# Moving the output matrix, the transposes and the gates of an adaptive-norm block, and one key-sum addition per unit

### What does this kernel compute?

```python
h = _layernorm(x) * (1 + ca) + sa
# attention: Q, K, V = h @ W.T + b ; Q, K = elu(Q) + 1, elu(K) + 1
KV = jnp.einsum('bshd,bshe->bhde', K, V)
K_sum = K.sum(axis=1)
Z = 1.0 / (jnp.einsum('bshd,bhd->bsh', Q, K_sum) + 1e-06)
out = jnp.einsum('bshd,bhde,bsh->bshe', Q, KV, Z).reshape(b, s, E) @ Wo.T + bo
x = x + ga * out
h = _layernorm(x) * (1 + cb) + sb
# experts
gates = _top_k_softmax(cos_scores + route_scores, 2)
h1 = jax.nn.gelu(jnp.einsum('bsd,edh->bseh', h, w1) + b1)
out = jnp.einsum('bse,bsed->bsd', gates, jnp.einsum('bseh,ehd->bsed', h1, w2) + b2)
x = x + gb * out
```

### Which lines change?

The running key sum lies in `hid_g`, where the gated activations lie later, as two 256-wide halves for the two tiles of a unit: GpSimd adds a unit's keys in one instruction of 512, and `sum_k` adds the halves up by two matmuls in one bank. The product of the masked matrix with the output weights, its scaling and its split are a unit later for both batches, and the masking is spread over two steps. The transposes of unit 0 after its second norm go into the last `step_a`, into another bank; the last two key-value products, some of VectorE's small work and the second key sum change places around `step_e(-1)`, and eleven filling matmuls become seven.

The diff, without most of its context ("..." is left-out text; the indent is cut by eight):

```diff
@@ L125, buffers @@
 hid_g = sb("hid_g", [P, 2, 2, 2 * P])
+k_sum = hid_g
...
 mod_of = setup_f[0:B, 4 * E:8 * E].rearrange("b (k e) -> b k e", k=4)
-ga_bo = hid_g[0:B, 0, 0, :]
@@ L170, buffers @@
 v_sb = sb("v_sb", [P, 2, 2, E])
-k_sum = sb("k_sum", [P, B, E])
...
 ksum_row = sb("ksum_row", [P, B, E])
+ga_bo = ksum_row[0:B, 0, :]
@@ L271, helpers @@
+def norm_bank(u):
...
+    return bank[1] if u.nth(0) else bank[0]
@@ L383, GpSimd @@
       .then_inc(const_ready, 1)
-    gp.memset(k_sum[:, :, :], 0.0).then_inc(a_kst, 1)
+    gp.memset(k_sum[:, :, :, :], 0.0).then_inc(a_kst, 1)
@@ L414, GpSimd/add_ksum @@
         b = u.batch()
-        for t in range(2):
...
-            wait(pool, a_fm, u.count(2, t + 1))
-            wait_alone(pool, met_g, a_kst, u.count(2, t + 1))
-            add = gp.tensor_tensor(k_sum[:, b, :], k_sum[:, b, :], k_sb[:, u.h, t, :], ALU.add)
-            add.then_inc(a_kst, 1)
+        wait(pool, a_fm, u.count(2, 2))
+        wait_alone(pool, met_g, a_kst, u.count(1, 1))
+        gp.tensor_tensor(k_sum[:, b, :, :], k_sum[:, b, :, :], k_sb[:, u.h, :, :], ALU.add).then_inc(a_kst, 1)
@@ L529, GpSimd/step_e @@
     def step_e(u):
+        if u.nth(0):
+            lo_e(u, 0)
...
             exp_gates(u.plus(1))
+        if u.nth(0):
+            lo_e(u, 1)
         if u.nth(-1):
+            rstd_e(unit(1))
...
             make_qz(u.plus(4))
-        if u:
+        if u and not u.nth(0):
...
             wait_alone(pool, met_g, e_gTr, u.count(1, 2))
-        if u:
+        if u and not u.nth(0):
@@ L567, GpSimd program @@
     make_qz(unit(2))
-    rstd_e(unit(1))
@@ L650, ScalarE/normalise_e @@
             act.wait_ge(modrow_read, 2)
-        if u.nth(6):
+        if u.nth(7):
@@ L659, ScalarE, new place @@
+    def hi_e(u):
...
+        wait(act, e_tp, u.count(1, 1))
+        if u.nth(1):
+            act.wait_ge(a_v, NU - 1)
+        wait(act, e_f1, u.count(NP, -NP))
+        ac.activation(tr_hi[:, place_e(u), :, :].rearrange("p c n -> p (c n)"), norm_bank(u)[:, :], ACT.Copy)\
+          .then_inc(e_hi, 1)
@@ L668, ScalarE/step_a @@
     def step_a(u):
-        if u.nth(UPB + 3):
+        if u.nth(UPB + 4):
@@ L676, ScalarE/step_a @@
         exp_qk(u, 0)
+        if u.nth(NU - 1):
+            square(unit(0))
+            hi_e(unit(0))
@@ L686, ScalarE/step_a @@
             hi_o(unit(0))
-        if u.nth(NU - 1):
-            square(unit(0))
@@ L709, ScalarE program @@
     normalise(u0.plus(1))
...
-    def hi_e(u):
...
-        wait(act, e_tp, u.count(1, 1))
-        if u.nth(1):
-            act.wait_ge(a_v, NU - 1)
-        wait(act, e_f1, u.count(NP, -NP))
-        ac.activation(tr_hi[:, place_e(u), :, :].rearrange("p c n -> p (c n)"), bank[0][:, :], ACT.Copy)\
-          .then_inc(e_hi, 1)
@@ L750, ScalarE/step_e @@
             hi_hid(u, 0)
+        if u.nth(0):
+            hi_hid(u, 1)
@@ L775, ScalarE/step_e @@
             hi_hid(u, 3)
-        if u.nth(3):
+        if u.nth(4):
...
     pipeline(ac, step_a, 0, 2, UPB)
-    hi_e(u0)
@@ L851, TensorE/step_a @@
             attend(unit(1))
+            tp_e(unit(0))
...
             sum_k(0, bank[0][:, 0:E])
-        if u.nth(UPB + 2):
+        if u.nth(UPB + 3):
@@ L866, TensorE/step_a @@
             attend(unit(0))
+        if u.nth(NU - 1):
+            kv(u.plus(-1))
         v(u)
-        if u.plus(-1):
+        if u.plus(-1) and not u.nth(NU - 1):
@@ L913, TensorE/sum_k @@
-        pe.wait_ge(a_kst, 2 * UPB * (b + 1) + 1)
+        pe.wait_ge(a_kst, UPB * (b + 1) + 1)
         pe.wait_ge(cent_n2_ready, 1)
-        te.matmul(to, ones_f, k_sum[:, b, :], start=True, stop=True).then_inc(f_ksum, 1)
+        for t in range(2):
+            last = te.matmul(to, ones_f, k_sum[:, b, t, :], start=(t == 0), stop=(t == 1))
+        last.then_inc(f_ksum, 1)
...
         if b:
-            pe.wait_ge(e_sq, 12)
+            pe.wait_ge(e_sq, 14)
@@ L955, TensorE/tp_e @@
         wait(pe, e_h, u.count(1, 1))
-        if u.plus(1):
+        if u.plus(1) and not u.nth(0):
             wait(pe, o_x1, u.count(1, 2))
-        transposes(nat[:, 1, :, :], bank[0]).then_inc(e_tp, 1)
+        transposes(nat[:, 1, :, :], norm_bank(u)).then_inc(e_tp, 1)
@@ L980, TensorE/first @@
             pe.wait_ge(w_ready, NU)
+            pe.wait_ge(a_fm, 2 * NU - 1)
@@ L1042, TensorE/step_e @@
             first(u.plus(1), 0)
+            kv(unit(NU - 1))
@@ L1072, TensorE/step_e @@
         if u.nth(-1):
-            fill(bank[6], 11)
-        if u.nth(3):
+            fill(bank[6], 7)
+            sum_k(1, bank[6][:, 0:E])
+        if u.nth(4):
@@ L1081, TensorE/step_e @@
             route(u.plus(2))
-        if u.nth(-1):
-            sum_k(1, bank[6][:, 0:E])
     pipeline(te, step_a, 2, 4, UPB)
-    tp_e(u0)
-    kv(unit(NU - 1))
@@ L1212, VectorE/feature_map @@
             wait(dve, a_kv, u.count(1, -1))
-            wait(dve, a_kst, u.count(2, -1))
+            wait(dve, a_kst, u.count(1, 0))
@@ L1246, VectorE/keep_ksum @@
-    def mask_kv(b):
+    def mask_kv(b, c):
...
         wait(dve, f_m, b)
-        for c in range(NC):
-            for half in HALVES:
-                rows = slice(half, half + 64)
-                last = ve.scalar_tensor_tensor(kv_b[rows, c, :],
-                                               ksum_row[rows, b, c * P + half:c * P + half + 64],
-                                               bv_sb[rows, c:c + 1], kv_acc[rows, b, c, :], ALU.mult, ALU.add)
+        for half in HALVES:
+            rows = slice(half, half + 64)
+            last = ve.scalar_tensor_tensor(kv_b[rows, c, :],
+                                           ksum_row[rows, b, c * P + half:c * P + half + 64],
+                                           bv_sb[rows, c:c + 1], kv_acc[rows, b, c, :], ALU.mult, ALU.add)
...
-        dve.wait_ge(f_step, b + 1)
+        dve.wait_ge(f_step, NC * (b + 1))
@@ L1323, VectorE/lo_e @@
         wait(dve, e_hi, u.count(1, 1))
-        TT(tr_lo[:, h, :, :].rearrange("p c n -> p (c n)"), bank[0][:, :],
+        TT(tr_lo[:, h, :, :].rearrange("p c n -> p (c n)"), norm_bank(u)[:, :],
...
         wait(dve, e_gelu, u.count(NP, p + 1))
+        if u.nth(0) and p == 0:
...
+            dve.wait_ge(f_ksum, B)
@@ L1409, VectorE/step_e @@
             gate(u, 1)
+            keep_ksum(1, bank[6][:, 0:E])
...
             gates_a(u.plus(1))
-        if u.nth(4):
+        if u.nth(-1):
+            stats_e(unit(1))
+            add_kv(unit(NU - 1))
+        if u.nth(5):
@@ L1423, VectorE/step_e @@
             gates_b(u.plus(1))
-        if u.nth(3):
-            place_kv(1)
@@ L1453, VectorE/step_e @@
             lo_hid(u, NP - 1)
-        if u.nth(-1):
-            keep_ksum(1, bank[6][:, 0:E])
         if u.nth(2):
-            mask_kv(1)
+            mask_kv(1, 0)
         if u.nth(3):
+            mask_kv(1, 1)
+            place_kv(1)
+        if u.nth(4):
@@ L1478, VectorE/step_a @@
         if u.nth(NU - 1):
+            lo_e(unit(0))
@@ L1486, VectorE/step_a @@
             ve.memset(kv_m[:, :, :], 0.0)
-            mask_kv(0)
+            mask_kv(0, 0)
+        if u.nth(UPB + 2):
+            mask_kv(0, 1)
             place_kv(0)
-        if u.nth(UPB + 2):
+        if u.nth(UPB + 3):
             scale_m(0, bank[1])
-        if u.nth(UPB + 3):
+        if u.nth(UPB + 4):
             lo_m(0, bank[1])
-        if u.nth(UPB + 4):
@@ L1500, VectorE/step_a @@
             modulate_e(unit(0))
-        if u.nth(NU - 1):
-            stats_e(unit(1))
@@ L1516, VectorE/step_a @@
     add_kv(unit(NU - 2))
-    lo_e(u0)
-    add_kv(unit(NU - 1))
```

### What does the profiler show before the change?

One profiled execution on the slowest core, in us unless ns is written; L12 is line 12 of the kernel. 1 busy time (PEld: TensorE's weight loads), 2 busy tenths in 40 slices (PEclk: granted clock), 3 DMA queues, 4 the chain that ended last, 5 costly groups with the idle time before them and its releaser, 6 DMA issues.

```text
span 365.0 us, 8829 instructions
## 1 busy us (share of the span) xinstructions
PE 348.8 (96%) x2780; PEld 326.2 (89%) x2780; DVE 287.4 (79%) x820; ACT 234.3 (64%) x516; POOL 263.0 (72%) x374
## 2 busy tenths in 40 slices
PE   7999999989999987899999999999999999999995
PEld 7877888878888876889999999999999999999895
DVE  4778777776757779989989898898898988886754
ACT  4486787887877754658466485684674855855541
POOL 3457999978975757787877988889889877655210
PEclk9999999999999999999999999999999999999999
DMA  7942630000000032142131422422324214224211
GB/s 264 331 158 79 210 90 0 2 1 2 0 2 4 1 118 73 46 145 86 63 110 41 144 88 61 135 79 78 108 55 128 87 58 144 89 59 145 97 50 57
DMA packets 23714, 31.79 MB, mean 87 GB/s; under 512 B 2289, under 2 KB 14205, under 8 KB 23681
## 3 DMA queue, kind: packets, MB, share of 16 engines
q1 hardware_dynamic: 23240, 31.34, 27.7%
q10 hardware_dynamic: 440, 0.04, 0.1%
HBM read 27.04 MB, written 4.34 MB: 86 GB/s over the span
## 4 chain that ended last, share of the span: by engine, by line
PE 58%; DVE 11%; POOL 7%; issue 4%; ACT 3%; DVEq 0%; POOLq 0%; ACTq 0%
PE bank L788 17%; PE bank L789 16%; PE bank L790 16%; PE bank L796 3%; DVE hid_g L1335 2%; PE bank L966 2%; DVE gT_f L1391 1%; PE bank L843 1%; POOL hid_pair L500 1%; PE bank L820 1%; PE bank L1007 1%; POOL rstd L389 1%; ACT hid_pair L739 1%; DVE bank L1313 1%; DVE den L1286 1%
## 5 line engine op out<-in xcount | busy, mean ns | idle before, releaser
L732 ACT ACTIVATE bank<-bank,cols_sb 128x256 f32<-128x256 f32 x128 | 51.4, 439 | 44.5 <-PE bank L790 44.3
L788 PE MATMUL bank<-tr_hi,w_hi 128*128 128x256 f32 x256 | 73.4, 287 | 0.7 <-DVE hid_g L1335 0.7
L789 PE MATMUL bank<-tr_lo,w_hi 128*128 128x256 f32 x256 | 72.3, 282 | 0.0
L790 PE MATMUL bank<-tr_hi,w_lo 128*128 128x256 f32 x256 | 72.1, 282 | 0.0
L788 PE MATMUL bank<-w_hi,hid_pair 128*128 128x256 f32 x252 | 70.6, 280 | 0.1
L790 PE MATMUL bank<-w_hi,hid_pair 128*128 128x256 f32 x252 | 70.4, 279 | 0.0
L789 PE MATMUL bank<-w_lo,hid_pair 128*128 128x256 f32 x252 | 70.4, 279 | 0.0
L500 POOL TENSOR_TENSOR hid_pair<-hid_g,hid_pair 128x512 fp32r<-128x512 f32 x42 | 54.3, 1294 | 7.1 <-ACT hid_pair L739 3.3
L788 PEld LDWEIGHTS bank<-tr_hi,w_hi 128*128 128x128 f32 x256 | 48.8, 191 | 1.0 <-DVE hid_g L1335 0.9
L790 PEld LDWEIGHTS bank<-tr_hi,w_lo 128*128 128x128 f32 x256 | 48.8, 191 | 0.0
L789 PEld LDWEIGHTS bank<-tr_lo,w_hi 128*128 128x128 f32 x256 | 48.8, 191 | 0.0
(11 more groups left out here) (161 smaller groups left out, 934.9 us busy)
## 6 DMA issues: line engine op xcount, KB each, us to landing
g_bc<-g_dram SPq DMA_DIRECT2D x64, 256.0 KB, 3.5
x_sb<-in_x SPq DMA_DIRECT2D x16, 256.0 KB, 3.2
out<-x_sb SPq DMA_DIRECT2D x15, 256.0 KB, 2.3
early<-in_wmod SPq DMA_DIRECT2D x3, 512.0 KB, 6.8
q_sb<-in_w SPq DMA_DIRECT2D x2, 512.0 KB, 6.4
q_sb<-in_w SPq DMA_DIRECT2D x1, 1024.0 KB, 9.4
mod_row<-mod_dram SPq DMA_DIRECT2D x1, 1024.0 KB, 6.2
q_sb<-in_wqkvT SPq DMA_DIRECT2D x2, 384.0 KB, 5.2
```

The costliest lines, as they stand in the source:

```text
L732: last = ac.activation(half, half, ACT.Gelu, bias=b1_sb[:, e:e + 1])
L788: te.matmul(out_ap, l_hi, r_hi, start=start, stop=False, skip_group_check=shared)
L789: te.matmul(out_ap, l_hi, r_lo, start=False, stop=False, skip_group_check=shared)
L790: return te.matmul(out_ap, l_lo, r_hi, start=False, stop=stop, skip_group_check=shared)
```

### What were the times without the change?

| | |
|---|---|
| time, median of 3 | 367.12 us (366.62 to 367.13) |
| the profiled execution's time | 367.11 us |
| its span | 365.0 us |
| TensorE matmul (PE) busy | 348.8 us, 96% |
| VectorE (DVE) busy | 287.4 us, 79% |
| GpSimd (POOL) busy | 263.0 us, 72% |
| ScalarE (ACT) busy | 234.3 us, 64% |
| granted TensorE clock | 1.00 throughout |

### Faster or slower?

Change in run time: -0.45%.

The changed kernel takes 365.69 us (median of 8, 365.10 to 366.65) beside 367.12 us for the kernel before: a ratio of 0.9955, 95% interval 0.994 to 0.997. It is faster by 1.1 to 2.2 us, about half of what was forecast. The profiled execution took 366.65 us.

A forecast was written before the change was run, and what follows sets the result against it. TensorE was taken to bound the kernel, busy throughout 220 to 340 us. Terms -1.2, -0.7, -0.7, -0.55 and +1.2 were summed to -2.05; with 1.0 us of waits saved, -3.0 in all: 364.1 us, range 361.3 to 366.2.

The forecast's parts named there:

- The expert product of unit 0 ahead of the last key-value product: Between the stages, at L843: TensorE's 0.7 us wait for the accumulator goes, for -0.7 us.
- The key sum earlier and gating ahead of its copy: Between the stages: key sum before the routing product, gating before the sum's copy; TensorE's wait for gating goes, -0.7 us.
- Four fillers fewer: Four of the eleven filling products on TensorE go, saving 0.55 us of their 1.50 us.
- Masking and matrix product spread and moved: At L924: with half the small VectorE operations and the output-weights product a unit later, TensorE's masked-matrix wait goes, -1.2 us.
- A microsecond of the waits from 135 to 200 saved: Unit 0's gates start earlier, but VectorE's work from 135 to 165 stays; of waits up to 200, only 1.0 us saved.
- Each key sum 0.59 us dearer on TensorE: Each key sum needs two products where one took 0.59 us at most: +1.2 us for both batches.
- GpSimd's addition off the path: GpSimd does one addition of 512 instead of two of 256, in about equal time and off the path.
- the forecast's first sum: Terms for the waits, fillers and key sums, before the 1.0 us of later waits, given as -2.05 us.
- The strongest way to the other side: Unit 8's attention product waits for batch two's later matrix, pushing back VectorE's full stretch: 4 us more, 368.2 us.

### Why was the prediction right in direction and half as large in fact?

The forecast was 3.0 us faster; measured are 1.4 us, 365.69 us against 367.12, ratio 0.9955 (0.994 to 0.997). The time lies in the range of 361.3 to 366.2 us. The main cause of the gain is the moves between the two stages: with them alone the kernel took 365.17 us, 0.9944 of the kernel before. The main cause of its smallness is the output matrix a unit later: in the kernel before, that part alone made it 368.53 us, 1.3 us slower, and with that part alone taken out of the change the time fell to 364.69 us. That the forecast came this near is in part luck, as waits that it had not counted made up for some of what failed.

- *The expert product of unit 0 ahead of the last key-value product hides the 0.7 us wait for the accumulator.* Right: 0.73 us before, none after.
- *The key sum earlier and gating ahead of its copy save 0.7 us.* Right: 0.68 us before, none after. Two more waits there, 0.60 us for the residual addition and 0.15 us for the split of unit 1, also went, which the forecast had not counted.
- *Four fillers fewer, 0.55 us.* About right: at the pace of 0.12 us from start to start they are 0.48 us.
- *Masking and matrix product spread and moved: the wait of 1.2 us for the masked matrix gone.* This is the step that failed. I took the distance of a unit for slack, but masking and placing had moved by a unit too: the second half and the placing still ran in the step right ahead of the product. The wait was 1.02 us, against 1.15 before. Each half also began beside a GpSimd instruction and was held till that ended, two or three times a batch in place of once, so that with both batches counted the masking instructions held VectorE 6.1 us (0.95 + 2.09 + 1.49 + 1.54) where they had held it 4.1 us (1.98 + 2.09, the first two lines below). The other lines are the changed kernel's second half for batch 0, VectorE's and then GpSimd's:

```profile
78.62 1.98 DVE L1255 SCALAR_TENSOR_TENSOR early<-ksum_row,cols_sb,kv_acc 64x64 f32<-64x64 f32 x4
174.24 2.09 DVE L1255 SCALAR_TENSOR_TENSOR early<-ksum_row,cols_sb,kv_acc 64x64 f32<-64x64 f32 x4
```

```profile
85.85 0.70 DVE early L1265
86.55 0.01 issue
86.56 1.30 DVE early L1265
```

```profile
85.17 1.29 POOL L420 TENSOR_TENSOR hid_g<-hid_g,k_sb 128x512 f32<-128x512 f32 x1
86.40 0.16 POOL L440 MEMSET early<- 128x32 f32 x1
86.48 1.28 POOL L467 TENSOR_TENSOR early<-q_sb,ksum_row 128x512 f32<-128x512 f32 x1
```

  The first 64x64 operation, 0.28 us when alone, ends at 86.55, some 0.1 us after the key-sum addition does; the second ends at 87.86, 0.1 us after GpSimd's product for the denominators. The Trainium skill, "SBUF — State Buffer", section "Who interferes with whom", states that a VectorE instruction with two SBUF inputs contends with a GpSimd instruction that reads SBUF, and calls the port pair that they share an exclusive lock; by that rule, the trace agrees: 1.30 us against 0.28. But the longer masking does not explain the loss. With the masking whole and the product left a unit later, it held VectorE 3.7 us, and the kernel still took 366.56 us (0.9981 of the kernel before): the wait for the masked matrix was gone, and TensorE waited 1.21 us for the next split operand instead. What the product in its old place had covered stood open when it was moved. Batch 1 shows the same: the waits for the split operand of attention around its matrix were 0.65 and 0.29 us before, and 0.75 and 0.38 us one unit later after the change. On traces lined up behind their start (aligned), the changed kernel loses 0.63 us there, and the one with the matrix put back 0.05.
- *A microsecond of the waits from 135 to 200 saved.* Failed. TensorE came to the attention product of unit 3 (138.29 us) 2.5 us ahead of the kernel before, by the aligned traces, and by the transposes of unit 4 it was 2.2 us ahead; its waits from that product to 160 us grew from 4.1 to 4.9 us, beside a VectorE with the same work, busy for 9.44 of 10 us from 140 to 150. A microsecond of needless clearing on VectorE there raised TensorE's wait by 1.04 us and the time by 1.2 us (366.92 against 365.69 us; 0.77 us by the aligned traces).
- *Each key sum 0.59 us dearer on TensorE, 1.2 us in all.* Mis-sized: 0.44 us for the first (0.68 us from start to the next start, against 0.24) and 0.33 us for the second (0.76 against 0.43), 0.77 us in all. And the key sum as a part is no cost that can be told: with it put back to two additions and one matmul the kernel took 366.23 us, ratio 0.9958, the same as the change. The forecast had GpSimd's addition off the path; its being over sooner lets the next one start sooner and so holds the masking less: 1.55 against 1.99 us, with TensorE's wait behind it 0.63 against 1.17 us. That this pays for the matmul is argued from two traces that lie 0.54 us apart, less than the medians can tell.

The balance closes on the aligned traces. Up to unit 13 of the first stage the forecast had 0.6 us gained (1.2 for the matrix less 0.6 for a key sum); traced are 0.03. From there to the attention product of unit 3, early in the second stage, it had 1.35 (0.7 + 0.7 + 0.55 less 0.6); traced are 2.5, since more waits went and the key sum was cheaper. Behind it, it had 1.0 more; there 0.9 were lost, 0.3 in VectorE's full stretch and the rest around batch 1's matrix. That makes 1.65 us in place of 3.0. The terms of the forecast's first sum, as written, come to -1.95 and not -2.05, and 364.1 and 4 to 368.1 and not 368.2; neither changes it. The strongest way to the other side, attention of unit 8 caught waiting for the later matrix, did not happen: that product began 0.38 us late, and for its own split operand.

### What carries over to other kernels?

A step moved later gives slack only if what feeds it stays; compare the distance of producer to consumer before and after, not the place of the consumer. Even where the feeder stays, look at which wait the moved step had covered in its old place: here one of 1.21 us opened there. Splitting a run of small VectorE operations with two SBUF inputs over two steps can double what they lose to GpSimd: look at what GpSimd runs beside each piece. Where TensorE waits in a stretch that VectorE fills, a gain of TensorE ahead of the stretch can come back in it as longer waits, and work added to VectorE shows up in the time. When two traces are compared, line them up behind the start, and look whether the granted clock differs between them.

### What did the runs show of the hardware?

The start differs from execution to execution by more than some of these effects, and not by what was changed. The second bias matmul of unit 0 began at 18.23 us in the kernel before, 19.43 in the changed one, 18.37 with the matrix put back, 19.24 with the key sum put back, 19.63 with the masking whole; the changed kernel and the ones with the matrix put back or the masking whole are the same program up to there. The twenty warming matmuls of 256 columns took 4.00 us in the kernel before and 4.61 in the changed one, where the first attention matmuls after them still came 0.43 and 0.42 us apart before settling at 0.23:

```profile
11.61 4.61 PE L903 MATMUL bank<-b_r 128*128 128x256 f32 x20
16.02 0.63 PE L795 MATMUL bank<-hid_pair,tr_hi 128*128 128x512 f32 x1
16.45 0.60 PE L796 MATMUL bank<-hid_pair,tr_hi 128*128 128x512 f32 x1
16.87 0.40 PE L797 MATMUL bank<-hid_pair,tr_lo 128*128 128x512 f32 x1
17.11 0.39 PE L795 MATMUL bank<-hid_pair,tr_hi 128*128 128x512 f32 x1
```

Half the pace and then the whole is what TensorE's two levels, 1.2 and 2.4 GHz, would give; the row of the granted clock shows 1.00 for this slice, so here the level is read from the pace alone. In the trace of the kernel with matrix and key sum both put back the row does show it: the same twenty matmuls took 4.55 us, beside a granted clock of 0.93 in the first 10 us and 0.73 in the next 10. The start makes a difference of 1.2 us between two profiles of nearly the same kernel, as large as the effect in question. Traces are therefore compared from a common point behind the start.

The clock also fell once in mid-kernel. With a microsecond more of VectorE work, TensorE stood 2.44 us in one wait; half a microsecond behind it the matmuls of 256 columns went from 0.12 us apart to 0.21 and stayed so until 143.0 us, beside a granted clock of 0.69 from 140 to 145 us. In the changed kernel, with a wait of 1.40 us at this place, the clock stayed at 1.00.
